# b1 written into the W1 banks by ScalarE and VectorE in place of b1 products on TensorE

## The diff under test

From tile 3 on (the fourth) no b1 products are issued. In the first three tiles TensorE makes each quarter of b1, spread over 128 partitions, once in `bC`, and ScalarE copies it into the new tile `b1s`. Later ScalarE copies the gate half of b1 into a gate bank as soon as the sigmoid has read it, and VectorE the linear half into a linear bank as soon as `dve_glu` has read it; the W1 products of both sets accumulate onto that (`start` is false). The waits of the W1 products and their signals change accordingly. The scratch of dynamic DMA is set to 8192 bytes, and `b1s` takes 8 KB of each partition.

```diff
+B1_ORDER = (2, 0, 3, 1)
...
-    nc = bass.Bass("TRN2", target_bir_lowering=False)
+    nc = bass.Bass("TRN2", target_bir_lowering=False, dynamic_dma_scratch_size=8192)
...
+    b1s = sa("b1_rows", [128, E2])
...
             if kc == 0:
                 e.wait_ge(a_xT, p + 1)
                 if p >= 3:
-                    e.wait_ge(v_gl[s], p)
-                    e.wait_ge(v_gl[1], p - 2)
+                    e.wait_ge(a_pg[s], p - 2)
+                    e.wait_ge(v_pa[s], p - 2)
...
-            first = kc == 0 and (s == 0 or p < 3)
-            end = p >= 3 and s == 1 and kc == KC - 1
+            first = kc == 0 and p < 3
+            end = p >= 3 and kc == KC - 1
...
-        if p >= 3 and s == 1 and ks[-1] == KC - 1:
-            i.then_inc(t_w[1], 1)
+        if p >= 3 and ks[-1] == KC - 1:
+            i.then_inc(t_w[s], 1)
...
-    def pe_bias(e, p):
-
-        e.wait_ge(v_gl[1], p)
-        for b, q in ((0, 2), (1, 0), (2, 3), (3, 1)):
-            i = e.matmul(bk[b][:, 0:512], onesb[32 * q:32 * q + 32, :], brow[32 * q:32 * q + 32, :],
-                         start=(b >= 2), stop=(b < 2), skip_group_check=True)
-        i.then_inc(t_w[0], 1)
+    def pe_b1_row(e, n):
+
+        q = B1_ORDER[n]
+        if n:
+            e.wait_ge(a_b1, n)
+        e.matmul(bC[:, 0:512], onesb[32 * q:32 * q + 32, :], brow[32 * q:32 * q + 32, :],
+                 start=True, stop=True, skip_group_check=True).then_inc(t_b1, 1)
...
             pe_w1(e, p, 0, range(0, KC))
-            pe_bias(e, p)
...
+    def act_b1_row(e, n):
+        q = B1_ORDER[n]
+        e.wait_ge(t_b1, n + 1)
+        e.activation(b1s[:, 512 * q:512 * (q + 1)], bC[:, 0:512], Act.Copy).then_inc(a_b1, 1)
+
+    def act_b1_gate(e, p, s):
+
+        e.wait_ge(a_sg[s if p > 3 else 1], p if p > 3 else s + 1)
+        e.wait_ge(a_b1, 4)
+        e.activation(w1_banks(p, s)[0][:, 0:512], b1s[:, 512 * (2 + s):512 * (3 + s)], Act.Copy).then_inc(a_pg[s], 1)
...
             if 1 <= p <= NT:
                 act_sig(e, p - 1, 1)
+            if 4 <= p < NT:
+                act_b1_gate(e, p, 1)
...
                 act_sig(e, p, 0)
+                if p + 1 < NT:
+                    act_b1_gate(e, p + 1, 0)
...
                 act_sig(e, p, 0)
                 act_cv(e, p, 1)
+                if p + 1 < NT:
+                    act_b1_gate(e, p + 1, 0)
                 act_cv(e, p, 2)
...
+    def dve_b1_lin(e, p, s):
+
+        e.wait_ge(v_gl[s if p > 3 else 1], p if p > 3 else s + 1)
+        e.wait_ge(a_b1, 4)
+        e.tensor_copy(w1_banks(p, s)[1][:, 0:512], b1s[:, 512 * s:512 * (s + 1)]).then_inc(v_pa[s], 1)
...
             dve_glu(e, p - 1, 1)
+            if 4 <= p < NT:
+                dve_b1_lin(e, p, 1)
...
                     dve_glu(e, p, 0)
+                    if p + 1 < NT:
+                        dve_b1_lin(e, p + 1, 0)
```

More of the change, by code:

```diff
@@ L253, in build_nc @@
     d_o = [sem("d_out0"), sem("d_out1")]
+    t_b1 = sem("t_b1_row")
+    a_b1 = sem("a_b1_row")
+    a_pg = [sem("a_b1_in_gate0"), sem("a_b1_in_gate1")]
+    v_pa = [sem("v_b1_in_lin0"), sem("v_b1_in_lin1")]
     p_set = sem("p_memsets")
@@ L688, in pe @@
         pe_bias_half(e, 0, 0)
+        pe_b1_row(e, 0)
         pe_w1(e, 1, 0, range(0, 4))
@@ L692, in pe @@
         pe_bias_half(e, 1, 0)
+        pe_b1_row(e, 1)
         pe_w1(e, 2, 0, range(0, KC))
         pe_bias_half(e, 2, 0)
+        pe_b1_row(e, 2)
         pe_w1(e, 0, 1, range(0, KC))
         pe_bias_half(e, 0, 1)
+        pe_b1_row(e, 3)
         pe_w1(e, 1, 1, range(0, KC))
@@ L882, in act @@
         act_sig(e, 0, 0)
+        act_b1_row(e, 0)
         act_sig(e, 1, 0)
+        act_b1_row(e, 1)
         act_w1(e, 1, (1, 3))
         act_sig(e, 2, 0)
+        act_b1_row(e, 2)
         act_w1(e, 1, (5, 7))
         act_sig(e, 0, 1)
+        act_b1_row(e, 3)
+        act_b1_gate(e, 3, 0)
         act_sig(e, 1, 1)
+        act_b1_gate(e, 3, 1)
         act_xT(e, 3)
@@ L1194, in dve @@
         dve_glu(e, 0, 1)
+        dve_b1_lin(e, 3, 0)
         ln_b(e, 3)
@@ L1199, in dve @@
         dve_glu(e, 1, 1)
+        dve_b1_lin(e, 3, 1)
         ln_b(e, 4)
```

## The program it belongs to

```python
xn = _layernorm(x)                              # x: (4, 8192, 1024)
# branch 1
h = xn @ W1 + b1                                # 1024 -> 2048
a, g = split(h, 2)
u = a * sigmoid(g)
conv = depthwise_conv(u, softmax(conv_shared_weight))   # 15 taps, 16 heads share a filter
y1 = conv @ W2 + b2
# branch 2
hh = act_quant(xn) @ ternary(w1).T              # 1024 -> 4096
hh = silu(depthwise_conv1d(hh, conv_w, conv_b))         # 3 taps
y2 = act_quant(hh) @ ternary(w2).T              # 4096 -> 1024
return x + y1 + y2
```

## The kernel as it stood

| | |
|---|---|
| timed runs | 1577.01 and 1611.15 us, median 1594.08 us |
| profiled execution | 1406.34 us; span of its slowest core 1404.8 us |
| granted TensorE clock, mean of each die | 0.979 and 0.993 |
| busy in the span | TensorE 95%, VectorE 74%, ScalarE 55%, GpSimd 41% |
| 200 to 300 us (in the tile loop) | TensorE 96.48 us, VectorE 64.29 us, ScalarE 51.46 us |
| 120 to 200 us (in the tile loop) | TensorE 78.34 us, VectorE 48.07 us, ScalarE 53.38 us |
| TensorE's b1 products, 100 to 470 us: wait for VectorE's `xglu` | 3.9 us in 6 waits, the longest 1.6 us |

### Profiler output for the unedited kernel

How to read it: one execution, slowest core, us unless ns; L and a number is a source line. 1 busy time by engine, 2 the same in 40 slices (tenths; PEclk the granted TensorE clock), 3 DMA queues, 4 the chain that set the end, 5 groups by cost and what they waited for, 6 DMA issues and landing times.

```text
span 1404.8 us, 29025 instructions; the slowest of 8 cores (1388.9 to 1404.8 us)
## 1 busy us (share of the span) xinstructions
PE 1333.6 (95%) x9134; PEld 808.7 (58%) x9183; DVE 1035.0 (74%) x1929; ACT 773.2 (55%) x1151; POOL 573.1 (41%) x609
## 2 busy tenths in 40 slices
PE   3799999999899979999999999999999999999998
PEld 1344444444444656666666666666666666666653
DVE  6565655766574597888888888887888888878874
ACT  2347666355466676555555555555555555555540
POOL 5352322576675104334333243333432443334335
PEclk8899999999899999999999999999999999999999
DMA  9979999339976301232133222421322224213223
GB/s 278 312 246 304 316 315 303 119 105 269 238 247 227 126 17 16 58 95 62 46 77 84 55 62 50 103 62 46 73 77 65 62 47 105 62 46 64 75 59 90
DMA packets 86133, 177.86 MB, mean 127 GB/s; under 512 B 40888, under 2 KB 41032, under 8 KB 85984
## 3 DMA queue, kind: packets, MB, share of 16 engines
q1 hardware_dynamic: 63376, 96.88, 22.1%
q10 hardware_dynamic: 17792, 61.77, 14.6%
q0 software_dynamic: 4816, 17.37, 7.5%
HBM read 124.28 MB, written 42.81 MB: 119 GB/s over the span
## 4 chain that ended last, share of the span: by engine, by line
PE 79%; issue 6%; DVE 4%; POOL 4%; DMA 3%; ACT 3%; ACTq 1%; DVEq 0%; POOLq 0%; SPq 0%
PE bk L658 31%; PE bk L676 15%; PE bk L678 8%; PE bT L678 7%; PE bk L583 4%; PE bk L581 4%; PE bk L642 3%; PE bk L641 3%; DMA q<-fw2t 2%; PE bC L623 1%; DMA q<-W 1%; POOL q L481 1%; ACTq L773 1%; POOL lnc L451 1%; PE bT L554 1%
## 5 line engine op out<-in xcount | busy, mean ns | idle before, releaser
L658 PE MATMUL bk<-nTw,q 128*128 128x258 bf16 x4096 | 496.3, 274 | 11.1 <-DVE y L1104 10.6
L840 ACT ACTIVATE tapA<-bk,cb_c,cw_c 128x256 f32<-128x256 f32 x512 | 287.0, 561 | 362.9 <-PE bk L658 353.2
L658 PEld LDWEIGHTS bk<-nTw,q 128*128 128x128 fp8e4 x4096 | 398.4, 98 | 112.5 <-issue 19.1
L676 PE MATMUL bk<-q,n2T 128*128 128x512 fp8e4 x1024 | 388.4, 379 | 1.7 <-DVE n2T L1154 1.6
L1097 DVE SCALAR_TENSOR_TENSOR tapA<-bk,cw_c,tapA 128x256 f32<-128x256 f32 x512 | 241.3, 479 | 149.2 <-ACT tapA L840 147.5
L542 POOL TENSOR_TENSOR qt<-h2a,s2b 128x1024 f32<-128x1024 f32 x64 | 157.3, 2464 | 330.7 <-DVE n2T L1154 180.2
L542 POOL TENSOR_TENSOR qt<-h2b,s2b 128x1024 f32<-128x1024 f32 x64 | 158.2, 2483 | 254.6 <-DVE n2T L1154 160.3
L1104 DVE SCALAR_TENSOR_TENSOR y<-bk,cw_c,tapA 128x256 f32<-128x256 f32 x512 | 222.0, 474 | 0.3
L583 PE MATMUL bk<-W1s,xnT 128*128 128x512 bf16 x512 | 203.1, 397 | 5.4 <-issue 4.9
L581 PE MATMUL bk<-W1s,xnT 128*128 128x512 bf16 x478 | 189.7, 397 | 6.9 <-DVE W1s L994 5.4
L678 PE MATMUL bk<-q,n2T 128*128 128x512 fp8e4 x512 | 194.1, 379 | 0.0
(11 more groups left out here) (108 smaller groups left out, 1392.3 us busy)
## 6 DMA issues: line engine op xcount, KB each, us to landing
stg<-fw2t ACTq DMA_DIRECT2D x40, 512.0 KB, 10.5
xr<-xin SPq DMA_DIRECT2D x33, 512.0 KB, 11.4
scr_r<-rt SPq DMA_DIRECT2D x32, 512.0 KB, 5.5
ro<-scr_r SPq DMA_DIRECT2D x32, 512.0 KB, 3.8
ro<-xin POOLq DMA_DIRECT2D x32, 512.0 KB, 6.1
out<-ro SPq DMA_DIRECT2D x32, 512.0 KB, 3.0
q<-fw1t ACTq DMA_DIRECT2D x31, 512.0 KB, 12.7
q<-fw2t ACTq DMA_DIRECT2D x24, 512.0 KB, 14.6
```

Of the source, the lines that this page charges most:

```text
L658: i = e.matmul(bank[:, 0:258], q1[:, kc * HID + hc * 128:kc * HID + (hc + 1) * 128], nTw[:, o:o + 258], start=(kc == 0), stop=(kc == KC - 1))
L676: e.matmul(b0[:, 0:512], lhs, q2[:, hc * D:hc * D + 512], start=(hc == 0), stop=(hc == HC - 1))
L840: e.activation(tapA[:, (k % 4) * WIN:(k % 4 + 1) * WIN], bank[:, 1:1 + WIN], Act.Identity, bias=cbc[:, hc:hc + 1], scale=cwc[:, hc * 3 + 1 ...
```

## Measured

New time over old: 1.0073, so slower.

The changed kernel took 1417.71 us (median of 11 runs, 1414.93 to 1419.7), the kernel before, on the same chip, 1409.32 us (median of 10 runs). The ratio is 1.0073, with a 95% interval of 1.0057 to 1.009: slower by about 10 us. The profiled 1406.34 us stands for the kernel before.

What follows compares the result with a forecast made beforehand. The prediction took the tile loop to be bound mostly by TensorE. A 12 us gain less 3 us for copies and start gave about 9 us (0.6%) off 1594.08 us: 1584 us, range 1555 to 1610 us.

Steps and rivals of the forecast that it cites:

- idle for a quarter or more of the tile loop: Tile loop: ScalarE and VectorE both have this idle time; VectorE's two copies per tile take at most 0.69 us each.
- the chain that ended last: Tile loop: mostly TensorE, busy over 94% of most stretches, but also VectorE's normalisation, GpSimd's clipping and some transfers.
- 0.33 us of an odd tile: Between last W1 and first filter product: 0.64 us with b1 products, 0.31 us without; 0.33 us given back in 15 tiles.
- 0.5 us of an even tile: Even tiles: the wait for the previous gate's product goes as well; put at 0.5 us in each of 15 tiles.
- 12 us as the gain: Thirty tiles without b1 products: 15 x 0.33 + 15 x 0.5 = 12 us on a profiled span of 1404.8 us.
- The way to the other side: ScalarE's copies delay weight units and convT evacuations: 30 x 1.2 us less 12 us, 24 us more, about 1618 us.
- 3 us for ScalarE's copies and the longer start: Copies ahead of filter evacuations and next xnT, plus four added b1 products with evacuations at the start: 3 us lost.
- The absolute level: Whole kernel: forecast 1584 us, taken from a timed level of 1594.08 us; two earlier timed runs lay 34 us apart.

## Looking back

### Why the prediction was wrong

- The prediction forecast 0.6% faster, and the kernel became 0.7% slower (1.0073 of before). It held VectorE to be idle for a quarter or more of the tile loop and priced the copies there at nothing, though it named VectorE's normalisation and GpSimd's clips as parts of the chain that ended last. That step failed. VectorE is in a ring (engines that wait for each other in turn) that paces the tiles from about 21 on: sigmoid, gate product, statistics of a later tile, GpSimd's rstd, cast and clips, ScalarE's ternary units, next sigmoid. **The main cause of the slowdown is the copy into the linear bank of set 1 that stands between the gate product and the statistics: it stretches that step from 0.61 to 1.47 us and ten tiles (21 to 31) from 134.9 to 142.9 us.** With this copy moved behind the statistics, and all else of the change kept, they took 134.1 us and the kernel 1.0018 of before (0.9984 to 1.0052). With one VectorE addition of the same length put at that place in the old kernel, which keeps its b1 products, they took 142.8 us and the kernel 1.0089. Only this step of the ring was varied; its other steps are read from the waits in the traces.
- The Trainium skill ("PSUM — Partial Sum Buffer", Engine vs sequencer instructions) says that the queues of ScalarE, VectorE and GpSimd are strictly first in, first out. The trace agrees: the statistics start 0.61 us behind the copy's start (323.60 after 322.99 us), though they need nothing from it.
- It priced a tile's b1 products at 0.33 to 0.5 us of TensorE and took 12 us as the gain. The 0.33 us of an odd tile was read soundly, with four products side by side in 0.40 us; the 0.5 us of an even tile was assumed. The step that failed is to take all of this as time of the kernel. From tile 21 on TensorE isn't what ends last: without the b1 products and without any copy these ten tiles took 134.88 us against 134.92 us, and the whole kernel 0.9983 of before, with an interval (0.9941 to 1.0024) that includes no gain at all and excludes 12 us.
- Of the packing of four products of 32 rows the Trainium skill ("TensorE: Matmul & The Clock Gate", Part 3: Packing small matmuls — row/col tiling) states a measured gain of 3.07 times. Here four took 0.40 us where four full ones take 0.86 us at a distance of 0.215 us, 2.2 times: the same in kind, but smaller.
- The way to the other side that it named, ScalarE's copies ahead of the evacuations of the filter products (`convT`) that TensorE's W2 products wait for, was the wrong engine. Without these copies the kernel took 1.009 of before and W2 still waited 14.1 us for `convT`; with them and without VectorE's copies it took 1.0014. The waits of TensorE were where the ring's delay showed, not where it came from.
- It took 3 us for ScalarE's copies and the longer start together. The start cost half of that: tiles 2 to 3 went from 16.93 to 18.43 us, and back to 16.83 us without the b1 rows and their evacuations. Together with the 8.0 us of tiles 21 to 31 that is 9.5 us, near the 10 us measured; the 1.8 us more in tiles 5 to 21 lie within the spread of the cores there.
- The absolute level was a second error: 1584 us stands on two timed runs of 1577 and 1611 us, where the profiled execution of the same kernel took 1406.34 us. That level was there to be read, and the range (1555 to 1610 us) missed it.
- Open: what the b1 products cost in tiles 5 to 21. With them alone gone from the old kernel's tiles, and nothing in their place, the medians fell from 135.12 to 132.34 us (tiles 5 to 15) and from 76.04 to 73.42 us (15 to 21). Part of this can be the clock: in the trace before, four cores had a mean granted clock of 0.976 to 0.982 and took 135.6 to 136.8 us for tiles 5 to 15, the four at 0.991 to 0.994 took 131.1 to 134.6 us. The kernel as a whole took 1.0037 of before, with two cores at a granted clock of 0.81 in a stretch of 100 us; in its four runs with every core's mean clock at 0.985 or above it took 1396.3 to 1402.4 us, against 1398.3 to 1402.7 us before. With the four b1 rows at the start kept, the same tiles took 136.95 and 76.26 us. Whether so little work at the start changes the later tiles, or the spread of the cores does, is not shown.

### What to carry to other kernels

Before work is moved to an engine because it has idle time, follow what that engine releases next: an instruction put ahead of something that another engine waits for can cost nearly its whole length in every round, however idle the engine is (here 0.8 us a tile for 0.86 us). Where several engines pace each other, find the ring by the time of one round and put the added work behind the last thing on the ring, not ahead of it. A wait of the engine that was the bottleneck tells where a delay arrives; an experiment that keeps the suspected cause and moves it by one place in the order tells where it comes from.

### What the runs showed of the hardware that was not expected

One wait of TensorE for 3.10 us, ahead of the W2 product at 323.48 us in the kernel after, was followed by products at nearly half pace. The stretches around it (stretch, length, busy us of PE, PEld, DVE, ACT, POOL, granted clock, DMA share, GB/s):

```profile
317.00:320.00 3.00, 3.00 (x16) 1.34 (x14) 1.95 (x2) 2.30 (x2) 3.00 (x2) 1.00 0.84 214
320.00:323.40 3.40, 0.37 (x2) 0.00 (x0) 1.10 (x2) 2.93 (x5) 2.52 (x3) 1.00 0.97 277
323.40:327.30 3.90, 3.83 (x11) 1.41 (x12) 3.13 (x8) 3.75 (x5) 1.00 (x5) 0.57 0.92 274
327.30:332.00 4.70, 4.70 (x23) 2.15 (x22) 4.15 (x8) 0.17 (x1) 3.57 (x8) 0.99 1.02 245
```

The granted clock was 1.00 ahead of the wait, 0.57 (mostly the lower level, 1.2 GHz) in the 3.9 us behind it, where products stand 0.43 us apart, and 0.99 in the 4.7 us after that, where they stand 0.215 us apart. So TensorE lost more here than the wait's own length, in a tile that it doesn't pace.

The length of a wait alone doesn't tell whether the clock falls. On the same core TensorE waited 3.37 us ahead of the W2 product at 380.24 us, and from 380.2 to 384.1 us the granted clock was 1.00, with 18 products in the 3.9 us where the other wait was followed by 11. In the kernel with the copy moved behind the statistics, products at 321.79 and 324.26 us, only 2.47 us apart, were followed by a granted clock of 0.51 from 324.3 to 327.7 us.
